# Mixture stage of a gated transformer kernel: the list of token numbers from one-hot products, and rows fetched by it, in place of a scatter

## The chip, the cores and the metric

The kernel runs on one core of a Trainium2 chip. The metric is the device time of one execution in microseconds (us); lower is better. Runs of this kernel agree within about 0.1%, so a change of 0.2% or more can be told from none.

## The reference

Four layers act on `x` of 64 x 64 tokens of 128 numbers each (4096 tokens). Each layer adds an attention over a second sequence and a feed-forward part, both scaled by tanh gates. The change lies in the last feed-forward part, a mixture of experts:

```
x = layernorm(x) into this part; T = 4096 tokens
scores = sigmoid(x @ gate_weight.T)                 # 32 experts in 4 groups of 8
sc = scores + gate_bias
the 2 best groups by the sum of their 2 best sc; in them the 6 best experts
tw = chosen scores / their sum * 0.2
routed = sum over chosen e of tw_e * (silu(x @ w_gate_e) * (x @ w_up_e)) @ w_down_e
shared = (silu(x @ sg) * (x @ su)) @ sd
anchor = the same form for one of 16 local groups, set by the best expert, times 0.1
out = x_before + tanh(g) * (routed + shared + anchor)
```

Each token uses 2 of 4 groups, so there are 6 pairs of groups. Tokens are sorted by pair, so that a tile of 128 tokens needs the weights of 2 groups only. Sorted lists are padded to whole tiles: 32 tiles of tokens become 37 (`MIX_TILES`).

## The kernel before

All engines run programs written out by hand, and meet by semaphores. The program has nine parts; each engine passes from part to part when all four compute engines have finished the last one. The mixture is part 9, class `Mixture`.

**Head of the stage.** `stats` and `normalise` (DVE, with POOL for the inverse root) make normalised tokens in 8 groups of 4 tiles; PE transposes them (`turn_tokens`) and multiplies with the gate (`logits`, L1951). POOL copies the tokens into `rows` (in `arena_b`), one row of 180 numbers for each token: x, 48 shares, rstd, shift, token number. `choose` (DVE) finds the pair of groups, then marks it (`mark`); PE counts the marks (`places`); DVE goes on, in the same function, from L2203 with candidates (`max`, L2212) and from L2216 with the shares `w`, down to L2246. `slots` (L2253 on) turns counts into a slot for each token and an owner pair for each sorted tile. `split_weights` splits the expert weights (`k.w3`) into a high and a low part for products in three passes.

**The scatter.** POOL waits for the slots and issues 32 indirect DMAs (L2384), one for each tile of 128 tokens, that write the rows to `mixed_dram` in sorted order. That buffer had been filled with a blank row (token number out of bounds) in the first part (L2735), for the padding. SP waits for all 32 and loads the sorted rows in 4 chunks (L2401) to `arena_b`.

**The tile loop.** For each sorted tile j of 37 there are three turns u = 3j + n: n = 0 for the shared and anchor experts, n = 1 and 2 for the two groups. In turn u PE runs `up(u)` (products, L1987 to L1989, in three passes), `turn(u-1)` (transposes of the hidden values, L2009 to L2014), `down(u-2)` (L2024 to L2031). ACT runs `silu(u)` (L2085, L2086, L2090) behind `up(u)`, `turned(u-1)` (L2098 to L2101), and, in turns with n = 1, `normalise(j+2)` (L2076), which needs tile j+2's row. DVE runs `weigh(u)`: a product with the shares (L2319 to L2328), then a product with the SiLU (L2333); in turns with n = 1 also `x_split(j+1)`; in turns with n = 2 `finish(j-1)` (L2341), the sum with x, which signals `m_Y`. POOL waits for `m_Y` of tile j and writes the 128 results to their tokens with an indirect DMA (L2389). Each engine works in the order of its program.

Of the kernel before, what the change touches and what calls it, by code (L numbers as in the profile page):

```python
# [16 lines left out]
F32 = mybir.dt.float32  # L17
# [1279 lines left out]
def expert_constants():  # L1297
# [12 lines left out]
    SORT_W(c, "first32")[:] = E3 - np.arange(E3)[None]  # L1310
    SORT_W(c, "token")[:] = row[:, None] * TILES + np.arange(TILES)[None]
# [575 lines left out]
class Mixture:  # L1887
# [9 lines left out]
    CHUNK, RING = 10, 4  # L1897

    def __init__(self, k):
        self.k = k  # L1900
        n, u = MIX_TILES, 3 * MIX_TILES
        self.s, self.past = k.signals(
            {x: GROUPS for x in ("stats", "rstd", "xn", "lnT", "hT", "logits", "m_rows")}
            | {"m_exp": 1, "m_chosen": 1, "counts": 1, "kept": 1, "places": 1, "slots": 1, "owner": 1, "m_sent": 16 * TILES,
               "m_tables": 16, "wsplit": 4, "m_first": 1}
            | {x: n for x in ("m_xn", "m_x", "m_Y")} | {x: u for x in ("up", "silu", "hid", "pT", "hidT", "m_down")}
            | {f"in{i}": 16 for i in range(len(self.chunks()))}
            | {f"back{i}": 16 * len(range(i, n, self.RING)) for i in range(self.RING)})
        self.gate = ATT_W(k.att_w, "gate3")

    def chunks(self):
        return [(a, min(a + self.CHUNK, MIX_TILES)) for a in range(0, MIX_TILES, self.CHUNK)]
# [13 lines left out]
    def sorted(self, j, name):  # L1926
        return MIX_COLS(self.k.arena_b[:, j * MIX_ROW:(j + 1) * MIX_ROW], name)
# [8 lines left out]
    def tensor(self, pe):  # L1936
# [18 lines left out]
        def places():  # L1955
# [4 lines left out]
            for half in range(2):  # L1960
# [11 lines left out]
                .then_inc(s["places"], 1)  # L1972

# [66 lines left out]
        places()  # L2040
        pe.wait_ge(k.loaded["f3"], 16 * k.loads["f3"])
# [17 lines left out]
    def scalar(self, act):  # L2059
# [10 lines left out]
        def normalise(j):  # L2070
            if j % self.CHUNK == 0:
                i = j // self.CHUNK
                act.wait_ge(s[f"in{i}"], past[f"in{i}"] + 16)
# [41 lines left out]
    def vector(self, dve):  # L2115
# [44 lines left out]
        def choose():  # L2160
# [5 lines left out]
            dve.tensor_tensor(rows[:, :, MIX_COLS.at["shift"][0]], self.at("shift"), self.at("rstd"), ALU.mult)  # L2166
            dve.tensor_copy(rows[:, :, MIX_COLS.at["id"][0]].bitcast(I32), self.table("token"))
# [34 lines left out]
            dve.drain().then_inc(s["m_chosen"], 1)  # L2202
            dve.tensor_scalar(self.at("top"), self.at("groups"), 1.0, -LOW, ALU.subtract, ALU.mult)  # L2203
# [10 lines left out]

            lead = self.by_tile("a")
# [6 lines left out]
            for t in range(TILES):  # L2222
# [11 lines left out]
            w = rows[:, :, MIX_COLS.at["w"][0]:MIX_COLS.at["w"][1]].rearrange("p t (q e) -> p t q e", q=G3)  # L2234
# [12 lines left out]
                              each(share, [P, TILES, G3, 8]), ALU.mult)  # L2247

        def slots():
# [21 lines left out]
            dve.tensor_copy(self.at("slot").bitcast(I32), self.at("best")).then_inc(s["slots"], 1)  # L2271
# [18 lines left out]
                .then_inc(s["owner"], 1)  # L2290

# [18 lines left out]
        def weigh(j, n, pair):  # L2310
# [3 lines left out]
            w_at = j * MIX_ROW + MIX_COLS.at["w"][0]  # L2314
# [29 lines left out]
        dve.wait_ge(s["m_tables"], past["m_tables"] + 16)  # L2344
# [5 lines left out]
        choose()  # L2350
        slots()
        dve.wait_ge(k.loaded["f3"], 16 * k.loads["f3"])
# [17 lines left out]
    def gpsimd(self, pool):  # L2370
        k, s, past = self.k, self.s, self.past
        rows = self.rows()
        for g in range(GROUPS):
# [4 lines left out]
            pool.tensor_copy(rows[:, at, 0:D], k.X[:, at, :]).then_inc(s["m_rows"], 1)  # L2378
        slot = self.at("slot").bitcast(I32)
        pool.wait_ge(k.s_blank, 16 * len(self.chunks()))  # L2380
        pool.wait_ge(s["m_rows"], past["m_rows"] + GROUPS)
        pool.wait_ge(s["slots"], past["slots"] + 1)
        for t in range(TILES):
            pool.indirect_dma_start(k.mixed_dram, bass.IndirectOffsetOnAxis(slot[:, t:t + 1], 0), rows[:, t, :], None)\  # L2384
                .then_inc(s["m_sent"], 16)
        for j in range(MIX_TILES):
            i = j % self.RING
            pool.wait_ge(s["m_Y"], past["m_Y"] + j + 1)
            pool.indirect_dma_start(k.out_rows, bass.IndirectOffsetOnAxis(self.sorted(j, "id").bitcast(I32), 0),  # L2389
                                    self.at(f"out{i}"), None, bounds_check=B * S - 1, oob_is_err=False)\  # L2390
                .then_inc(s[f"back{i}"], 16)
# [4 lines left out]
    def sync(self, sp):  # L2396
        k, s, past = self.k, self.s, self.past
        sp.dma_start(self.at("sort"), k.ins["sort"]).then_inc(s["m_tables"], 16)
        sp.wait_ge(s["m_sent"], past["m_sent"] + 16 * TILES)
        for i, (a, b) in enumerate(self.chunks()):  # L2400
            sp.dma_start(k.arena_b[:, a * MIX_ROW:b * MIX_ROW].rearrange("p (j d) -> p j d", d=MIX_ROW),  # L2401
                         k.mixed_dram[a * P:b * P, :].rearrange("(j p) d -> p j d", p=P)).then_inc(s[f"in{i}"], 16)
# [51 lines left out]
def kernel_inputs(a):  # L2454
# [66 lines left out]
    for g in range(G3):  # L2521
# [15 lines left out]
                  ("start", SLOT_TILES + 1), ("ones", P), ("first32", E3), ("token", TILES)])  # L2537
# [3 lines left out]
MIX_COLS = Columns([("x", D), ("w", G3 * 12), ("rstd", 1), ("shift", 1), ("id", 1), ("none", 1)])  # L2541
MIX_ROW = MIX_COLS.width
F3_COLS = MIX_UP + (G3 * 5 + 1) * P
# [38 lines left out]
                  + [(n, MIX_TILES) for n in ("owned", "third", "fifth", "one", "two")]  # L2582
# [3 lines left out]
class Kernel:  # L2586


    def __init__(self, nc, ins, out, ctx):
# [95 lines left out]
        self.s_cleared, self.s_blank = self.sem("cleared"), self.sem("blank")  # L2685
        self.mixed_dram = nc.dram_tensor("mixed_dram", (MIX_TILES * P, MIX_ROW), F32).ap()
# [38 lines left out]
    def load_late(self, sp, n):  # L2725

        if n == 0:
# [6 lines left out]
            for a, b in self.program[8].chunks():  # L2734
                sp.dma_start(self.mixed_dram[a * P:b * P, :].rearrange("(j p) d -> p j d", p=P),  # L2735
# [105 lines left out]
```

## Time and profile before

| what | value |
|---|---|
| median of 3 runs | 1877.93 us (1876.59 to 1878.63) |
| profiled execution, its own time | 1875.38 us |
| span of its instructions | 1873.5 us |
| busy: PE, PE weight loads | 76%, 55% |
| busy: DVE, ACT, POOL | 62%, 39%, 35% |
| mixture stage | 1434 to 1873.5 us of the span |

PE is TensorE, PEld its weight loads, DVE VectorE, ACT ScalarE, POOL GpSimd, SP SyncE; a q behind a name means the engine's queue. A row of the order of time gives start, duration, engine, line, operation, output<-input, shapes and count; in brackets, how long the engine idled before and what ended that. PEclk is the granted clock of TensorE as a share of 2.4 GHz.

### The profile page before, as it was taken

What the parts mean: (1) busy time and instruction counts of PE and PEld (TensorE: products, weight loads), DVE (VectorE), ACT (ScalarE), POOL (GpSimd) and SP (SyncE); (2) the same over time, 40 slices, a digit from 0 to 9 for tenths busy, and PEclk for the clock granted to TensorE, in tenths of its full rate; (3) what the DMA queues carried; (4) which work ended last, traced back from release to release, by engine and by line L of the source; (5) the groups of instructions that cost most, each with busy time, mean ns of one, the idle gap of its engine ahead of it and who ended that gap; (6) DMA issues with size and microseconds to landing.
All of it is one profiled execution on the core that took longest, in us unless ns stands there. A gap on an engine that the chain in (4) does not pass through costs nothing.

```text
span 1873.5 us, 38334 instructions
## 1 busy us (share of the span) xinstructions
PE 1423.9 (76%) x12649; PEld 1028.0 (55%) x12649; DVE 1152.5 (62%) x3088; ACT 739.1 (39%) x1494; POOL 655.2 (35%) x771
## 2 busy tenths in 40 slices
PE   5999588894429947997259559987996306999997
PEld 2666255554416624666259335554665305888886
DVE  4777476774335526877236476876887873666664
ACT  2655144342115524663047332334663002444443
POOL 3332133322755534442444215653342052111111
PEclk9999699996559977997579787997998557999999
DMA  2049700000112231240031220000000013000000
GB/s 106 17 109 305 220 1 2 1 2 15 54 58 81 79 66 35 52 190 23 30 84 33 79 60 1 1 1 24 19 8 11 1 46 93 8 7 10 10 10 8
DMA packets 83612, 91.71 MB, mean 49 GB/s; under 512 B 7730, under 2 KB 69819, under 8 KB 82400
## 3 DMA queue, kind: packets, MB, share of 16 engines
q1 hardware_dynamic: 71808, 66.83, 12.2%
q0 software_dynamic: 11616, 22.44, 4.4%
q8 instruction: 110, 1.80, 0.4%
q14 instruction: 78, 0.64, 0.1%
HBM read 46.02 MB, written 44.46 MB: 48 GB/s over the span
## 4 chain that ended last, share of the span: by engine, by line
PE 52%; DVE 17%; POOL 9%; issue 8%; DVEq 6%; ACT 3%; DMA 3%; POOLq 1%; SPq 0%; ACTq 0%
PE psum L225 4%; PE psum L954 4%; PE psum L2031 4%; PE psum L213 3%; PE psum L201 3%; PE psum L1988 3%; PE psum L1987 3%; PE psum L1989 3%; PE psum L252 2%; POOL region_dram L1248 2%; DVE psum L439 2%; DVEq L438 2%; PE psum L1397 2%; PE psum L270 2%; PE psum L1405 2%
## 5 line engine op out<-in xcount | busy, mean ns | idle before, releaser
L368 ACT ACTIVATE work<-psum 128x1024 f32<-128x1024 f32 x128 | 131.3, 1026 | 152.1 <-DVE psum L439 151.0
L561 POOL TENSOR_SCALAR work<-work,const,zero 128x512 f32<-128x512 f32 x240 | 186.9, 812 | 0.0
L437 DVE TENSOR_REDUCE top<-psum 128x16 f32<-128x1024 f32 x128 | 156.1, 1219 | 42.8 <-PE psum L201 42.8
L361 ACT ACTIVATE work<-psum 128x512 f32<-128x512 f32 x256 | 138.9, 595 | 99.8 <-PE psum L213 99.5
L439 DVE TENSOR_TENSOR psum<-psum,top 128x1024 f32<-128x1024 f32 x128 | 157.8, 1233 | 9.9 <-issue 0.4
L225 PEld LDWEIGHTS psum<-Vblk,work 128*64 128x64 f32 x4096 | 130.2, 138 | 41.7 <-issue 22.5
L201 PE MATMUL psum<-work 64*64 64x512 f32 x1024 | 148.4, 653 | 5.2 <-issue 3.2
L225 PE MATMUL psum<-Vblk,work 128*64 128x64 f32 x4096 | 146.4, 224 | 5.4 <-DVE work L451 5.3
L213 PEld LDWEIGHTS psum<-const,work 128*128 128x128 f32 x1024 | 116.4, 143 | 60.7 <-issue 49.3
L622 POOL TENSOR_TENSOR rstd<-veps,minus_half 128x4 f32<-128x4 f32 x54 | 54.7, 1012 | 246.3 <-DVE veps L615 245.6
L213 PE MATMUL psum<-const,work 128*128 128x128 f32 x1024 | 139.4, 280 | 0.0
L2389 POOL DMA_INDIRECT out_dram<-work,arena_b x37 | 36.3, 981 | 274.1 <-DVE work L2341 272.3
L1987 PE MATMUL psum<-f_high,hx_high 128*128 (+1 forms) x259 | 99.5, 384 | 1.1 <-DVEq L112 1.1
L558 POOL TENSOR_TENSOR gate<-gate 128x1 f32<-128x1 f32 x32 | 6.9, 216 | 266.3 <-ACT work L346 163.2
L1261 POOL DMA_INDIRECT parts_dram<-work x71 | 69.4, 978 | 65.6 <-DVEq L1203 43.4
L1988 PE MATMUL psum<-f_low,hx_high 128*128 (+1 forms) x259 | 90.7, 350 | 0.0
L1989 PE MATMUL psum<-f_high,hx_low 128*128 (+1 forms) x259 | 90.5, 350 | 0.0
L2090 ACT ACTIVATE work<-psum 128x512 f32<-128x512 f32 x74 | 44.2, 597 | 112.0 <-PE psum L1989 112.0
L449 DVE RECIPROCAL rsum<-psum 128x16 f32<-128x16 f32 x128 | 32.3, 253 | 79.4 <-PE psum L225 79.3
L2328 DVE TENSOR_TENSOR work<-psum,arena_b 128x512 f32<-128x512 f32 x74 | 51.2, 692 | 46.7 <-PE psum L1989 46.0
L2333 DVE TENSOR_TENSOR work<-work 128x512 f32<-128x512 f32 (+1 forms) x111 | 69.4, 625 | 16.1 <-issue 0.5
L2031 PE MATMUL psum<-arena_a,work 128*128 x592 | 78.2, 275 | 0.0
(416 smaller groups left out, 3345.6 us busy)
## 6 DMA issues: line engine op xcount, KB each, us to landing
region_dram<-X SPq DMA_DIRECT2D x16, 1152.0 KB, 12.6
work<-ctx_t_dram SPq DMA_DIRECT2D x32, 256.0 KB, 2.9
work<-region_dram SPq DMA_DIRECT2D x71, 72.0 KB, 1.9
X<-parts_dram POOLq DMA_DIRECT2D x16, 256.0 KB, 5.6
arena_b<-f_w_dram SPq DMA_DIRECT2D x2, 2048.0 KB, 11.8
arena_a<-f_w_dram SPq DMA_DIRECT2D x2, 1984.0 KB, 21.1
arena_a<-f_w_dram SPq DMA_DIRECT2D x2, 1536.0 KB, 12.9
mixed_dram<-blank SPq DMA_DIRECT2D x3, 900.0 KB, 10.5
```

The source lines that it names most:

```text
L201: last = pe.matmul(k.bank[2 * (c % 2) + n][b * S:(b + 1) * S, :], k.QT[gp][rows, at:at + S], k.Kblk[gp][rows, 2 * c + b, :, :], start=not ...
L213: last = pe.transpose(k.bank[4 + half][:, p * P:(p + 1) * P], k.probs[c % 2][:, at:at + P], ident)
L225: last = pe.matmul(k.bank[6][b * S:(b + 1) * S, p * S:(p + 1) * S], k.PT[c % 2][:, p * P + b * S:p * P + (b + 1) * S], k.Vblk[gp][:, at:at ...
L361: act.activation(k.PT[c % 2][:, half * GT:(half + 1) * GT], k.bank[4 + half][:, :], ACT.Copy).then_inc(s["PT"], 1)
L368: act.activation(k.probs[c % 2][:, :].rearrange("p (h n) -> p h n", h=H), k.scores[c % 2], ACT.Exp).then_inc(s["exp"], 1)
L437: dve.tensor_reduce(top, sc, AX_X, ALU.max)
L439: dve.tensor_tensor(sc, sc, top.unsqueeze(2).broadcast_to([P, H, S]), ALU.subtract).then_inc(s["shifted"], 1)
L561: last = pool.tensor_scalar(k.Kblk[gp][:, :, h, :], src, CONST(k.const, "head")[:, h:h + 1], k.zero[:, 0:1], ALU.mult, ALU.add)
L1987: pe.matmul(out, x[0], k.w3_parts[0][:, bass.ds(at, cols)], start=True, stop=False)
L1988: pe.matmul(out, x[0], k.w3_parts[1][:, bass.ds(at, cols)], start=False, stop=False)
L1989: return pe.matmul(out, x[1], k.w3_parts[0][:, bass.ds(at, cols)], start=False, stop=True)
L2031: last = pe.matmul(out, hidT[:, f * P:(f + 1) * P], k.w3d[:, bass.ds((pair[n - 1] * 5 + f) * P, P)], start=False, stop=(n == 2 and f == 3))
```

## The change

The rows are not scattered. They are stored to DRAM in token order by one plain DMA (rows of 136 numbers: 5 unused, x, rstd, shift, and a place for the token number that nothing writes); the shares go to a second buffer (48 numbers for each token), also by a plain DMA.

The list of token numbers in sorted order is made by PE. A slot is split into a tile number and a row in the tile. For each of the 32 tiles of tokens, `in_row` holds a one-hot mark of the row (128 x 128) and `in_tile` a one-hot mark of the sorted tile (128 x 37), times the token number less 2^20. Their 32 products (`numbers`) accumulate in one PSUM bank; DVE adds 2^20 (`ids`), so that empty slots hold a number out of bounds.

POOL then fetches for each sorted tile its 128 rows (`fetch`) and its 128 shares (`fetch_share`) with bounded indirect DMAs, into rings of 6 and 3 tiles. Four rows and three shares are fetched ahead; then, for each tile j, POOL waits for `m_Y`, writes the results, fetches the shares of j+3 and the rows of j+4. `normalise` (ACT) waits for the row's fetch tile by tile, `weigh` (DVE) for the shares'.

On DVE the order becomes: choose, candidates, slots (with the marks), shares, split. DVE no longer waits for the tables at the start of the stage, but in `choose`. The blank fill in the first part is gone, and the table of constants has 128 columns more.

```diff
-    CHUNK, RING = 10, 4
+    RING, SHARES, READ = 4, 3, 6
+    FETCHED = ("back4", "back5", "sent", "m_sent")
+    NONE = float(1 << 20)
     def __init__(self, k):
         self.k = k
         n, u = MIX_TILES, 3 * MIX_TILES
+        self.shares_at = TILES * MIX_ROW
+        self.share_at = self.shares_at + TILES * MIX_W
+        self.sorted_at = self.share_at + self.SHARES * MIX_W
+        self.tile_at = self.sorted_at + self.READ * MIX_ROW
         self.s, self.past = k.signals(
             {x: GROUPS for x in ("stats", "rstd", "xn", "lnT", "hT", "logits", "m_rows")}
-            | {"m_exp": 1, "m_chosen": 1, "counts": 1, "kept": 1, "places": 1, "slots": 1, "owner": 1, "m_sent": 16 * TILES,
-               "m_tables": 16, "wsplit": 4, "m_first": 1}
+            | {"m_exp": 1, "m_chosen": 1, "counts": 1, "kept": 1, "places": 1, "slots": 1, "owner": 1,
+               "m_tables": 16, "wsplit": 4, "m_first": 1, "m_w": 1, "m_wout": 16, "m_cols": 1, "m_stored": 16, "m_places": 4, "m_numbers": 1,
+               "m_ids": 1}
+            | {x: 16 * len(range(i, n, len(self.FETCHED))) for i, x in enumerate(self.FETCHED)}
+            | {f"g_sent{i}": 16 * len(range(i, n, self.SHARES)) for i in range(self.SHARES)}
             | {x: n for x in ("m_xn", "m_x", "m_Y")} | {x: u for x in ("up", "silu", "hid", "pT", "hidT", "m_down")}
-            | {f"in{i}": 16 for i in range(len(self.chunks()))}
             | {f"back{i}": 16 * len(range(i, n, self.RING)) for i in range(self.RING)})
         self.gate = ATT_W(k.att_w, "gate3")
-    def chunks(self):
-        return [(a, min(a + self.CHUNK, MIX_TILES)) for a in range(0, MIX_TILES, self.CHUNK)]
+    def fetched(self, eng, j):
+        x = self.FETCHED[j % len(self.FETCHED)]
+        eng.wait_ge(self.s[x], self.past[x] + 16 * (j // len(self.FETCHED) + 1))
+    def in_tile(self):
+        return self.k.arena_b[:, self.tile_at:self.tile_at + TILES * MIX_TILES].rearrange("p (t j) -> p t j", t=TILES)
+    def in_row(self, q):
+        at = MIX_BUF.at["silu30"][0] + q * 8 * P
+        return self.k.work[:, at:at + 8 * P].rearrange("p (t n) -> p t n", t=8)
+    def ids(self, j):
+        return self.at("ids").bitcast(I32)[:, j:j + 1]
...
-        return MIX_COLS(self.k.arena_b[:, j * MIX_ROW:(j + 1) * MIX_ROW], name)
+        at = self.sorted_at + j % self.READ * MIX_ROW
+        return MIX_COLS(self.k.arena_b[:, at:at + MIX_ROW], name)
+    def shares(self):
+        return self.k.arena_b[:, self.shares_at:self.share_at].rearrange("p (t w) -> p t w", t=TILES)
+    def share(self, j):
+        at = self.share_at + j % self.SHARES * MIX_W
+        return self.k.arena_b[:, at:at + MIX_W]
...
+        def numbers():
+            for t in range(TILES):
+                if t % 8 == 0:
+                    pe.wait_ge(s["m_places"], past["m_places"] + t // 8 + 1)
+                last = pe.matmul(k.bank[7][:, 0:MIX_TILES], self.in_row(t // 8)[:, t % 8, :], self.in_tile()[:, t, :],
+                                 start=(t == 0), stop=(t == TILES - 1))
+            last.then_inc(s["m_numbers"], 1)
...
         places()
+        numbers()
         pe.wait_ge(k.loaded["f3"], 16 * k.loads["f3"])
...
         def normalise(j):
-            if j % self.CHUNK == 0:
-                i = j // self.CHUNK
-                act.wait_ge(s[f"in{i}"], past[f"in{i}"] + 16)
+            self.fetched(act, j)
...
-            dve.tensor_tensor(rows[:, :, MIX_COLS.at["shift"][0]], self.at("shift"), self.at("rstd"), ALU.mult)
-            dve.tensor_copy(rows[:, :, MIX_COLS.at["id"][0]].bitcast(I32), self.table("token"))
+            dve.tensor_tensor(rows[:, :, MIX_COLS.at["shift"][0]], self.at("shift"), self.at("rstd"), ALU.mult)\
+                .then_inc(s["m_cols"], 1)
+            dve.wait_ge(s["m_tables"], past["m_tables"] + 16)
...
-            w = rows[:, :, MIX_COLS.at["w"][0]:MIX_COLS.at["w"][1]].rearrange("p t (q e) -> p t q e", q=G3)
+            w = self.shares().rearrange("p t (q e) -> p t q e", q=G3)
...
-            dve.tensor_copy(self.at("slot").bitcast(I32), self.at("best")).then_inc(s["slots"], 1)
+            slot, low = self.at("slot").bitcast(I32), self.at("most")
+            dve.tensor_copy(slot, self.at("best"))
+            dve.drain()
+            dve.tensor_scalar(slot, slot, P - 1, None, ALU.bitwise_and)
+            dve.drain()
+            dve.tensor_copy(low, slot)
+            dve.drain()
+            dve.tensor_tensor(self.at("best"), self.at("best"), low, ALU.subtract)
+            dve.tensor_scalar(self.at("veps"), self.table("token"), self.NONE, None, ALU.subtract)
+            dve.drain()
+            shape = [P, TILES, MIX_TILES]
+            dve.tensor_tensor(self.in_tile(), self.at("best").unsqueeze(2).broadcast_to(shape),
+                              self.table("start")[:, 0:MIX_TILES].unsqueeze(1).broadcast_to(shape), ALU.is_equal)
+            dve.drain()
+            dve.tensor_tensor(self.in_tile(), self.in_tile(), self.at("veps").unsqueeze(2).broadcast_to(shape), ALU.mult)
+            for q in range(4):
+                dve.tensor_tensor(self.in_row(q), low[:, q * 8:(q + 1) * 8].unsqueeze(2).broadcast_to([P, 8, P]),
+                                  self.table("number").unsqueeze(1).broadcast_to([P, 8, P]), ALU.is_equal)\
+                    .then_inc(s["m_places"], 1)
             shape = [P, MIX_TILES, E1]
...
+            dve.wait_ge(s["m_numbers"], past["m_numbers"] + 1)
+            dve.tensor_scalar(self.at("ids").bitcast(I32), k.bank[7][:, 0:MIX_TILES], self.NONE, None, ALU.add)\
+                .then_inc(s["m_ids"], 1)
...
-            w_at = j * MIX_ROW + MIX_COLS.at["w"][0]
+            w_at = self.share_at + j % self.SHARES * MIX_W
+            if n == 0:
+                i = j % self.SHARES
+                dve.wait_ge(s[f"g_sent{i}"], past[f"g_sent{i}"] + 16 * (j // self.SHARES + 1))
...
-        dve.wait_ge(s["m_tables"], past["m_tables"] + 16)
         stats(0)
         for g in range(GROUPS):
             if g < GROUPS - 1:
                 stats(g + 1)
             normalise(g)
         choose()
+        candidates()
         slots()
+        shares()
...
-            pool.tensor_copy(rows[:, at, 0:D], k.X[:, at, :]).then_inc(s["m_rows"], 1)
-        slot = self.at("slot").bitcast(I32)
-        pool.wait_ge(k.s_blank, 16 * len(self.chunks()))
-        pool.wait_ge(s["m_rows"], past["m_rows"] + GROUPS)
-        pool.wait_ge(s["slots"], past["slots"] + 1)
-        for t in range(TILES):
-            pool.indirect_dma_start(k.mixed_dram, bass.IndirectOffsetOnAxis(slot[:, t:t + 1], 0), rows[:, t, :], None)\
-                .then_inc(s["m_sent"], 16)
+            pool.tensor_copy(rows[:, at, MIX_COLS.at["x"][0]:MIX_COLS.at["x"][1]], k.X[:, at, :]).then_inc(s["m_rows"], 1)
+        pool.memset(k.arena_b[:, self.share_at:self.sorted_at + self.READ * MIX_ROW], 0.0)
+        pool.drain()
+        def fetch(j):
+            pool.indirect_dma_start(k.arena_b[:, self.sorted_at + j % self.READ * MIX_ROW:][:, 0:MIX_ROW], None, k.mixed_rows,
+                                    bass.IndirectOffsetOnAxis(self.ids(j), 0), bounds_check=B * S - 1, oob_is_err=False)\
+                .then_inc(s[self.FETCHED[j % len(self.FETCHED)]], 16)
+        def fetch_share(j):
+            pool.indirect_dma_start(self.share(j), None, k.share_rows, bass.IndirectOffsetOnAxis(self.ids(j), 0),
+                                    bounds_check=B * S - 1, oob_is_err=False).then_inc(s[f"g_sent{j % self.SHARES}"], 16)
+        pool.wait_ge(s["m_stored"], past["m_stored"] + 16)
+        pool.wait_ge(s["m_ids"], past["m_ids"] + 1)
+        for j in range(4):
+            fetch(j)
+        pool.wait_ge(s["m_wout"], past["m_wout"] + 16)
+        for j in range(3):
+            fetch_share(j)
         for j in range(MIX_TILES):
             i = j % self.RING
             pool.wait_ge(s["m_Y"], past["m_Y"] + j + 1)
-            pool.indirect_dma_start(k.out_rows, bass.IndirectOffsetOnAxis(self.sorted(j, "id").bitcast(I32), 0),
-                                    self.at(f"out{i}"), None, bounds_check=B * S - 1, oob_is_err=False)\
-                .then_inc(s[f"back{i}"], 16)
+            pool.indirect_dma_start(k.out_rows, bass.IndirectOffsetOnAxis(self.ids(j), 0), self.at(f"out{i}"), None,
+                                    bounds_check=B * S - 1, oob_is_err=False).then_inc(s[f"back{i}"], 16)
+            if j + 3 < MIX_TILES:
+                fetch_share(j + 3)
+            if j + 4 < MIX_TILES:
+                fetch(j + 4)
...
-        sp.wait_ge(s["m_sent"], past["m_sent"] + 16 * TILES)
-        for i, (a, b) in enumerate(self.chunks()):
-            sp.dma_start(k.arena_b[:, a * MIX_ROW:b * MIX_ROW].rearrange("p (j d) -> p j d", d=MIX_ROW),
-                         k.mixed_dram[a * P:b * P, :].rearrange("(j p) d -> p j d", p=P)).then_inc(s[f"in{i}"], 16)
+        sp.wait_ge(s["m_rows"], past["m_rows"] + GROUPS)
+        sp.wait_ge(s["m_cols"], past["m_cols"] + 1)
+        sp.dma_start(k.mixed_dram, self.rows()).then_inc(s["m_stored"], 16)
+        sp.wait_ge(s["m_w"], past["m_w"] + 1)
+        sp.dma_start(k.share_dram, self.shares()).then_inc(s["m_wout"], 16)
...
-MIX_COLS = Columns([("x", D), ("w", G3 * 12), ("rstd", 1), ("shift", 1), ("id", 1), ("none", 1)])
+MIX_COLS = Columns([("none", 5), ("x", D), ("rstd", 1), ("shift", 1), ("id", 1)])
 MIX_ROW = MIX_COLS.width
+MIX_W = G3 * 12
...
-        self.mixed_dram = nc.dram_tensor("mixed_dram", (MIX_TILES * P, MIX_ROW), F32).ap()
+        self.s_cleared = self.sem("cleared")
+        self.mixed_dram = nc.dram_tensor("mixed_dram", (P, TILES, MIX_ROW), F32).ap()
+        self.mixed_rows = self.mixed_dram.rearrange("p t w -> (p t) w")
+        self.share_dram = nc.dram_tensor("share_dram", (P, TILES, MIX_W), F32).ap()
+        self.share_rows = self.share_dram.rearrange("p t w -> (p t) w")
...
-            for a, b in self.program[8].chunks():
-                sp.dma_start(self.mixed_dram[a * P:b * P, :].rearrange("(j p) d -> p j d", p=P),
-                             self.blank.unsqueeze(1).broadcast_to([P, b - a, MIX_ROW])).then_inc(self.s_blank, 16)
```


## Rows read from the trace of the kernel before

**Rows 1.** Stretches of head and loop: busy PE, PEld, DVE, ACT, POOL; PEclk; DMA share.
```profile
1495.00:1562.00 67.00, 0.00 (x0) 0.00 (x0) 37.02 (x131) 0.00 (x0) 31.88 (x32) 0.50 0.19 60
1600.00:1664.00 64.00, 64.00 (x442) 56.67 (x441) 38.83 (x97) 28.18 (x72) 7.85 (x8) 1.00 0.03 9
```

**Rows 2.** Order of time, entry: start, us, engine line op, out<-in, count [idle before <-releaser].
```profile
1434.09 0.33 SPq L2398 DMA_DIRECT2D work<-sort_dram  x1
1437.41 0.68 DVE L2121 BATCH_NORM_STATS2 bn<-X 128x6 f32<-128x128 f32 x3 [3.39 <-DMA work<-sort_dram]
```

**Rows 3.** Order of time: the counts, the shares' first operation, the slots.
```profile
1493.52 0.57 PE L1971 MATMUL psum<-work 128*128 128x8 f32 x2
1493.81 1.23 DVE L2216 TENSOR_TENSOR work<-work 128x1024 f32<-128x1024 f32 x1
...
1510.82 0.16 DVE L2253 TENSOR_SCALAR work<-psum 128x8 int32<-128x8 f32 x1
1511.06 0.17 DVE L2255 TENSOR_SCALAR work<-work 128x8 int32<-128x8 int32 x1
...
1513.05 0.42 DVE L2269 TENSOR_REDUCE work<-work 128x32 f32<-128x256 f32 x1
...
1513.63 0.46 DVE L2275 TENSOR_TENSOR work<-work 128x296 f32<-128x296 f32 x1
```

**Rows 4.** The line of the scatters: shortest/median/longest in ns, first and last start.
```profile
L2384 POOL DMA_INDIRECT mixed_dram<-arena_b,work x32: 956/960/1172, 1514.5 to 1554.9; - x32
...
DMA to landing us min/median/max: 2.3/2.4/2.7
```

**Rows 5.** Order of time: ACT's first normalisations, PE's first transpose and first product.
```profile
1562.35 0.88 ACT L2076 ACTIVATE work<-arena_b 128x128 f32<-128x128 f32 x2 [71.89 <-DMA arena_b<-mixed_dram]
...
1562.98 0.45 PE L1976 MATMUL psum<-const,work 128*128 128x128 f32 x1 [68.89 <-ACT work L2076]
...
1564.51 0.47 PE L1987 MATMUL psum<-f_high,hx_high 128*128 128x128 f32 x1 [1.08 <-DVEq L112]
```

**Rows 6.** Order of time: first and last of the 36 instructions that split the weights.
```profile
1515.81 0.42 DVE L107 TENSOR_SCALAR work<-arena_a 128x512 int32<-128x512 int32 x1
...
1536.14 0.31 DVE L111 CAST f_high<-work 128x288 fp32r<-128x288 f32 x1
```

**Rows 7.** Order of time: the gate's last 16 products.
```profile
1461.04 3.46 PE L1951 MATMUL psum<-att_w,hT 128*128 128x32 f32 x16
```

**Rows 8.** DMA issues: names, queue, count, KB each, median us from issue to landing.
```profile
work<-region_dram SPq DMA_DIRECT2D x71, 72.0 KB, 1.9
...
arena_b<-mixed_dram SPq DMA_DIRECT2D x3, 900.0 KB, 6.3
```

**Rows 9.** Order of time in the tile loop, from one tile's sum (L2341) to the next.
```profile
1581.29 0.28 DVE L2341 TENSOR_TENSOR work<-psum,arena_b 128x128 f32<-128x128 f32 x1
...
1582.39 0.38 ACT L2086 ACTIVATE work<-psum 128x256 f32<-128x256 f32 x1
1582.39 0.99 POOL L2389 DMA_INDIRECT out_dram<-work,arena_b  x1 [26.53 <-DVE work L2341]
...
1582.88 0.28 DVE L2319 TENSOR_SCALAR work<-psum,gates 128x64 f32<-128x64 f32 x1 [1.31 <-ACT work L2086]
...
1585.91 0.49 ACT L2076 ACTIVATE work<-arena_b 128x128 f32<-128x128 f32 x1
...
1587.73 0.60 ACT L2090 ACTIVATE work<-psum 128x512 f32<-128x512 f32 x1 [1.34 <-PE psum L1989]
...
1588.68 0.69 DVE L2333 TENSOR_TENSOR work<-work 128x512 f32<-128x512 f32 x1
1589.29 0.29 DVE L2341 TENSOR_TENSOR work<-psum,arena_b 128x128 f32<-128x128 f32 x1
```

**Rows 10.** Order of time in the gated stage: a bounded indirect DMA directly behind another.
```profile
644.97 0.98 POOL L1261 DMA_INDIRECT parts_dram<-work  x1 [0.30 <-issue]
```

**Rows 11.** Line L1248, scatters of the gated stage (64 of 576-byte rows): landing.
```profile
DMA to landing us min/median/max: 2.3/2.3/3.4
```

More of the change, by code:

```diff
@@ L1310, in expert_constants @@
     SORT_W(c, "first32")[:] = E3 - np.arange(E3)[None]
+    SORT_W(c, "number")[:] = row[None]
     SORT_W(c, "token")[:] = row[:, None] * TILES + np.arange(TILES)[None]
@@ L2202, in choose, with candidates @@
             dve.drain().then_inc(s["m_chosen"], 1)
+        def candidates():
+            sc, gs = self.at("sc"), self.by_tile("top")
             dve.tensor_scalar(self.at("top"), self.at("groups"), 1.0, -LOW, ALU.subtract, ALU.mult)
@@ L2213, in choose, with shares @@
             dve.drain()
+        def shares():
+            cand, t8 = self.by_tile("cand"), self.by_tile("t8")
             lead = self.by_tile("a")
@@ L2246, in choose @@
             dve.tensor_tensor(w[:, :, :, 0:8], self.at("sc").rearrange("p (t q e) -> p t q e", t=TILES, q=G3),
-                              each(share, [P, TILES, G3, 8]), ALU.mult)
+                              each(share, [P, TILES, G3, 8]), ALU.mult).then_inc(s["m_w"], 1)
         def slots():
@@ L2536 @@
 SORT_W = Columns([("before", P), ("earlier0", TILES * E1), ("earlier1", TILES * E1), ("same", E1), ("first", E1),
-                  ("start", SLOT_TILES + 1), ("ones", P), ("first32", E3), ("token", TILES)])
+                  ("start", SLOT_TILES + 1), ("ones", P), ("first32", E3), ("token", TILES), ("number", P)])
 MIX_TILES = TILES + 5
@@ L2581 @@
                   + [(n, TILES) for n in ("veps", "rstd", "shift", "best", "most", "slot")]
-                  + [(n, MIX_TILES) for n in ("owned", "third", "fifth", "one", "two")]
+                  + [(n, MIX_TILES) for n in ("owned", "third", "fifth", "one", "two", "ids")]
                   + [(n, E1) for n in ("whole", "padded", "ends", "base")])
@@ L2684, in __init__ @@
         self.x_rows = self.x_dram.rearrange("p t d -> (p t) d")
-        self.s_cleared, self.s_blank = self.sem("cleared"), self.sem("blank")
-        self.mixed_dram = nc.dram_tensor("mixed_dram", (MIX_TILES * P, MIX_ROW), F32).ap()
+        self.s_cleared = self.sem("cleared")
[3 more added lines that the diff above has]
+        self.share_rows = self.share_dram.rearrange("p t w -> (p t) w")
         self.out_rows = out.rearrange("p t d -> (p t) d")
```

## Prediction

> **What bounds the kernel now.** I read the busy shares of the page first, then the stretches of the last stage, then its waits, its chain and its order of time. The stage (the mixture) has two halves. In its tile loop PE is busy for all of every stretch at full granted clock, while DVE, ACT and POOL have room: PE sets the period there. Ahead of the loop PE does nothing for 67 us, and its granted clock stands at half, 1.2 GHz [rows 1]. So the reader is to see a loop whose bound is PE, and a head in which PE only waits; whatever shortens the head is gained in full, and whatever makes another engine's turn in the loop longer than PE's is lost 33 times.
>
> In the head three things follow one another. At entry DVE idles 3.39 us for the load of the tables [rows 2]. Then DVE chooses experts, weighs them (from L2216 to L2253: 1510.82 - 1493.81 = 17.0 us) and computes slots [rows 3]. Then POOL issues 32 scatters from 1514.5 to 1554.9, one every 1.3 us, the last lands, four chunk loads follow [rows 4], and PE has its first transpose at 1562.98, after 68.89 us of idle time, and the first product at 1564.51 [rows 5]. DVE meanwhile splits the weights, 1515.81 to 1536.14 + 0.31 = 1536.45 [rows 6], and is done 26 us before anyone asks. The scatter, not DVE, ends last.
>
> **The head after the change, in times of the trace before.** With the scatter gone the end is DVE's: what is late next is the split, which now comes after longer slots and after the shares.
> - Entry: the tables are awaited later, in the choice, long after their landing. Of the 3.39 us some 0.1 stays for handing over: -3.3 us. The drops of all later times by it are put in at the end.
> - Slots begin when the counts are there, 1493.52 + 0.57 = 1494.1. Their old part up to the sum takes 1510.82 to 1513.05 + 0.42, 2.65 us [rows 3]: 1496.75.
> - Four small new steps (copy, AND, copy, subtract beside the token offset) at the pitch of 1510.82 to 1511.06 [rows 3], 0.25 us, and 0.1 for the fifth instruction: 1.1 us, 1497.85.
> - Two new operations on 32x37 = 1184 columns. L2216 does 1024 in 1.23 us [rows 3], so 1.42 each: 1500.7.
> - Four new ones on 1024 columns, 1.23 each: 1501.9 for the first, 1505.6 for the last. Then the owner arithmetic as it was, 1513.63 to 1515.81 [rows 3, 6], 2.2 us: 1507.8.
> - PE's 32 new products hold 128x128 weights and 37 columns. The nearest row is the gate, 16 products of 32 columns in 3.46 us at the half clock, 0.216 each [rows 7]: 6.9 us from 1501.9, so 1508.8. DVE, which converts the list, waits 1.0 us for it and needs 0.2: 1509.1. At the full clock PE would need half, the last quarter of marks would set 1506.5, and that wait would be nothing (-1.0). At twice the row, +6.9. I take the row, since the granted clock is half on both sides of this stretch [rows 1].
> - Shares, 17.0 us as before: 1526.1. Split, 20.6 us: 1546.7. First transpose to first product 1564.51 - 1562.98 = 1.5 [rows 5]: 1548.2 against 1564.51, -16.3 us. With the entry, **-19.6 us**.
>
> Hidden, and so at nothing: the store of the rows, and the first four fetches, which run under shares and split (they need to be there at 1546.7, and are issued from 1509.9 at 1.3 us each). The store of the shares begins at 1526.1; a 900 KB load took 6.3 us [rows 8], and the share fetches follow by about 1533 to 1537, some 12 us before DVE's first weighing; if it took that much longer, each further us would count. The blanking of the old buffer, four transfers, goes from the first stage's SP queue; behind it only expert weights and regions wait, which are used stages later; nothing gained. POOL's clearing of the ring runs while DVE works. The table grows by 128 columns, behind 25 us of work.
>
> **The loop after the change.** The old loop has all rows in SBUF. The new one fetches tile j+4 only after tile j's sum is ready (m_Y), and on POOL the fetch queues behind the scatter of j and the share fetch of j+3. ACT's normalisation of j+4 waits for it, and ACT works in order: the next SiLU is queued behind the waiting normalisation, the product with the share (L2333) waits for that SiLU, and the sum of tile j+1 (L2341) stands behind L2333 on DVE. So there is a new ring from one sum to the next, once per tile:
> - sum's end 1581.29 + 0.28 = 1581.57 to POOL's start 1582.39: 0.82 [rows 9]
> - two indirect DMAs ahead of the fetch, 0.98 + 0.30 each [rows 10]: 2.56
> - the fetch from issue to landing: L
> - normalisation 0.49, of which its successor on ACT overlaps 0.1 (two in a row took 0.88 [rows 5]): 0.40; SiLU 0.60; ACT to DVE, 1582.39 + 0.38 to 1582.88, 0.11; L2333 to the end of the sum, 1588.68 to 1589.29 + 0.29, 0.90 [rows 9]
>
> Together 5.39 + L. PE's period is 1589.29 - 1581.29 = 8.00 [rows 9]. The ring is hidden up to **L = 2.6 us**; beyond it each us costs 33 us, for the fetches of tiles 4 to 36.
>
> No gather is in this trace. Below, the scatters of 720-byte rows land in 2.3 us at least, 2.4 in the median, 2.7 at most, of which POOL's own 0.96 [rows 4]. A plain load of 72 KB, about the size of one fetch (128 rows of 544 bytes), lands in 1.9 from SP [rows 8], whose issue is shorter. Above, the slowest scatter of another stage took 3.4 [rows 11]. I take 2.5, the scatter's median and a little for reading memory in scattered rows: the ring is 7.9, just inside 8.0, no loss. At 2.7 it costs 3 us, at 3.4 it costs 26. The shares are not in the ring: tile 3's is issued at 1582.39 + 1.28 = 1583.67 and first used one period after 1582.88 [rows 9], 7.2 us later.
>
> Against it stands a neighbour effect. Under the split, DVE's SBUF operations ran beside the scatters, which took 0.956 to 1.172 us [rows 4]: at worst 0.2 more. The Trainium skill, "SBUF — State Buffer", section "Who interferes with whom", is harsher: a VectorE instruction with two SBUF inputs and a GpSimd instruction that reads SBUF exclude each other, and the later one waits for the whole of the earlier. By that rule a fetch that meets L2333 waits up to the whole of it. By the row the ring would be 8.1 and the loss 3 us.
>
> **The sum.** The profiled execution took 1875.38 us with a span of 1873.5, 2.55 below the median of 1877.93. Span 1873.5 - 19.6 = 1853.9, its time 1855.8, and for the median **1858.3**.
>
> **Rivals.**
> - A, forecast, 0.58: DVE ends the head last, the ring stays inside PE's period. 1856 to 1862.
> - B, 0.24: the gather lands in 2.6 to 3.1 us. For it: the margin is 0.1 us. Against it: the load of 72 KB. At 2.8 the ring is 8.2, +6.3 us: 1865; at 3.1, +16: 1875.
> - C, the other side, 0.07: the gather lands later than 3.2 us; from there 33 x (L - 2.6) exceeds the 19.6 gained. At the 3.4 of [rows 11], 8.79 per tile, +26: 1884, slower. For it: random rows, behind two other DMAs on one queue. Against it: 32 scatters in a row landed in 2.7 at most [rows 4].
> - D, 0.05: every fetch waits for the 0.69 of L2333 [rows 9] on DVE. Ring 5.39 + 2.5 + 0.69 = 8.58, +19 us: 1877, no change. Against it the 0.2 of [rows 4]. (This is the rule cited from the Trainium skill's SBUF page above.)
> - E, 0.06: the head is better than the sum, since the half clock rises during the 32 products (-1.0) and the split runs without POOL beside it (-1 to -2): 1854 to 1856.
>
> Half of B lies under 1866. From 1854 to 1873 are A, E and most of B: 0.85 or so. A change under 0.2% (3.8 us) can hardly be told from none here. Faster by more than that: A, E and nearly all of B, 0.86; within: the end of B, and D, 0.06; slower: 0.08.
>
> **What would show it.** Right: DVE's first statistics about 0.1 us after the stage's entry; PE's 32 products in about 7 us, ending about 1 us after DVE's owner arithmetic; DVE busy from there to the end of the split, and PE's first product within 2 us behind it, near 1545 on the new clock; ACT's normalisation ending a wait on a gather of 2.5 us, about 1.5 us later than before relative to PE, and no wait of PE on DVE in the loop; sums 8.0 us apart. Wrong: sums more than 8.1 us apart and waits of L2333 on ACT and of PE on L2333, with the gather's landing over 2.6; or PE's first product held by something other than the split, such as the share fetch or the fetch of tile 0.

## The result, and the profile after

| | median, us | runs | ratio to before, 95% interval |
|---|---|---|---|
| before | 1877.52 | 1876.59 to 1879.62, 6 runs | |
| after | 1871.23 | 1867.9 to 1872.96, 6 runs | 0.9963, 0.9951 to 0.9976 |

The change gained 6.3 us where 19.6 were forecast. Single runs spread more than the first three of the kernel before did: 17 later runs of it lie between 1874.12 and 1879.89 us, so a time from one run is told from another only when they are several us apart. The profiled execution after took 1867.9 us, its span 1866.1, 7.4 below before's 1873.5. The trace cuts the span into four pieces: up to VectorE's first BN_STATS2 of the stage, from there to the first product (head), to the last sum's start (loop), to the end (tail). Starts in us, worked out for all kernels from the rows of these lines:

| kernel | first statistics | first product | last sum | end | head | loop | tail |
|---|---|---|---|---|---|---|---|
| before | 1437.41 | 1564.51 | 1864.20 | 1873.50 | 127.10 | 299.69 | 9.30 |
| after | 1434.24 | 1551.31 | 1853.36 | 1866.11 | 117.07 | 302.05 | 12.75 |
| drain_each_tile | 1440.05 | 1557.10 | 1858.73 | 1862.87 | 117.05 | 301.63 | 4.14 |
| before_drain_each_tile | 1437.99 | 1565.02 | 1864.75 | 1869.09 | 127.02 | 299.74 | 4.34 |
| shares_ahead_of_list | 1438.42 | 1547.66 | 1849.81 | 1862.55 | 109.25 | 302.14 | 12.75 |
| gather_first | 1436.93 | 1553.95 | 1853.94 | 1866.69 | 117.02 | 299.98 | 12.76 |
| drain_ahead_of_gather | 1434.79 | 1551.86 | 1923.63 | 1927.92 | 117.07 | 371.77 | 4.29 |
| no_share_gather | 1436.54 | 1553.58 | 1853.61 | 1863.59 | 117.04 | 300.03 | 9.97 |
| list_twice | 1434.63 | 1565.34 | 1868.76 | 1881.51 | 130.71 | 303.43 | 12.75 |
| tables_waited_at_entry | 1439.41 | 1556.69 | 1857.51 | 1870.26 | 117.28 | 300.81 | 12.76 |
| three_edits | 1438.78 | 1548.04 | 1847.48 | 1851.34 | 109.26 | 299.44 | 3.86 |
| drains_in_all_stages | 1423.54 | 1532.82 | 1833.08 | 1836.94 | 109.28 | 300.26 | 3.85 |

Where the stage starts moves by some 5 us from run to run, from the stages ahead of it; head and tail repeat to 0.1 to 0.2 us, so effects there are read from the pieces. The loop repeats less well where its waits are the changed kernel's: 300.8 to 303.4 in five kernels with the same order of transfers. From before to after, the first product comes 13.2 us earlier, the loop is 2.4 longer, the tail 3.45 longer: -7.4.

Entry and head after, in order of time (start, length, engine line, [idle before <-releaser]); these answer to [rows 2, 3, 5, 6, 7]:
```profile
1434.18 0.33 SPq L2483 DMA_DIRECT2D work<-sort_dram  x1
1434.24 0.87 DVE L2158 BATCH_NORM_STATS2 bn<-X 128x6 f32<-128x128 f32 x4
...
1490.99 0.17 DVE L2298 TENSOR_SCALAR work<-psum 128x8 int32<-128x8 f32 x1 [0.40 <-PE psum L2000]
...
1497.62 4.62 DVE L2332 TENSOR_TENSOR work<-work 128x1024 f32<-128x1024 f32 x4
...
1498.89 13.87 PE L2008 MATMUL psum<-arena_b,work 128*128 128x37 f32 x64 [7.93 <-DVE work L2332]
...
1504.50 0.20 DVE L2352 SCALAR_TENSOR_TENSOR work<-work 128x37 int32<-128x37 f32 x1
1512.80 0.20 DVE L2355 TENSOR_SCALAR work<-psum 128x37 int32<-128x37 f32 x1 [8.10 <-PE psum L2008]
1512.91 1.22 DVE L2261 TENSOR_TENSOR work<-work 128x1024 f32<-128x1024 f32 x1
...
1529.91 0.42 DVE L107 TENSOR_SCALAR work<-arena_a 128x512 int32<-128x512 int32 x1
...
1549.79 0.45 PE L2014 MATMUL psum<-const,work 128*128 128x128 f32 x1 [37.03 <-DVEq L112]
...
1551.31 0.48 PE L2025 MATMUL psum<-f_high,hx_high 128*128 128x128 f32 x1 [1.08 <-DVEq L112]
```
The reader is to see one long wait: VectorE stops for 8.10 us (L2355) for a PE group that counts **x64** for 32 products. The entry's idle time is gone. PE is released by VectorE's split (DVEq L112), not by a scatter or a load.

The stretches after, [rows 1]'s view (PE, PEld, DVE, ACT, POOL busy; PEclk; DMA share; GB/s):
```profile
1485.00:1549.00 64.00, 18.64 (x78) 17.60 (x78) 50.26 (x179) 2.65 (x4) 7.39 (x7) 0.50 0.05 16
1600.00:1664.00 64.00, 63.98 (x441) 56.42 (x439) 38.95 (x96) 27.77 (x72) 24.89 (x24) 1.00 0.09 18
```
The head is now VectorE's, 50 of 64 us, and PE's granted clock there is 0.50, its 1.2 GHz level. In the loop POOL has three times the work that it had.

One turn of the loop after, answering to [rows 9]:
```profile
1665.59 0.28 DVE L2410 TENSOR_TENSOR work<-psum,arena_b 128x128 f32<-128x128 f32 x1
...
1666.70 1.02 POOL L2471 DMA_INDIRECT out_dram<-work  x1 [4.73 <-DVE work L2410]
...
1668.03 1.02 POOL L2458 DMA_INDIRECT arena_b<-share_dram,work  x1 [0.31 <-issue]
...
1669.36 1.00 POOL L2453 DMA_INDIRECT arena_b<-mixed_dram,work  x1 [0.30 <-issue]
...
1671.94 0.49 ACT L2113 ACTIVATE work<-arena_b 128x128 f32<-128x128 f32 x1 [2.19 <-DMA arena_b<-mixed_dram,work]
1672.34 0.58 ACT L2127 ACTIVATE work<-psum 128x512 f32<-128x512 f32 x1
1672.95 0.69 DVE L2402 TENSOR_TENSOR work<-work 128x512 f32<-128x512 f32 x1 [0.69 <-ACT work L2127]
1673.56 0.28 DVE L2410 TENSOR_TENSOR work<-psum,arena_b 128x128 f32<-128x128 f32 x1
```
From one sum's end, 1665.87, to the next's, 1673.84, every instant is in the ring that the prediction drew: 0.83 to POOL, 2.66 for two issues, 2.58 for the gather, 0.40, 0.61 and 0.89. The parts beside the gather make 5.39, as predicted. The gather's line, and the loop's waits (us in total, times, longest):
```profile
L2453 POOL DMA_INDIRECT arena_b<-mixed_dram,work x37: 997/1002/1252, 1513.9 to 1830.6; - x37
...
DMA to landing us min/median/max: 2.1/2.6/3.0
```
```profile
ACT work L2113 <- DMA arena_b<-mixed_dram,work: 73.0, 33, 2.6
...
DVE work L2402 <- ACT work L2127: 23.0, 32, 1.1
```
L was taken as 2.5 and is 2.6 in the median, the threshold itself; single gathers reach 3.0. The Trainium skill, "DMA: Bandwidth & Descriptors", section "Anatomy of one DMA — SWDGE (gpsimd) path", fits 2.0 us and bytes over 436e3 to such a transfer, an estimate of 2.2 us for these 70 KB; the trace has 2.6, and the trace decides.

The last instruction of POOL in the stage, a DRAIN on whose signal the kernel's end waits, before and then after (ns min/median/max, start):
```profile
L2451 POOLq DRAIN  x1: 5689/5689/5689, 1867.4 to 1867.4; - x1
```
```profile
L2537 POOLq DRAIN  x1: 9119/9119/9119, 1856.6 to 1856.6; - x1
```
It is 3.43 us longer, nearly all of the tail's growth of 3.45, with nothing left to compute. A drain is not counted as busy here, so the groups of busy instructions don't show it; it is seen when the last busy instruction is set against the span's end.

### The profile page after: what moved, and what is told of

The parts are those of the page before. It is cut to its first block, busy times and chain, and to the rows that moved or that the text cites. A ratio compares the mean times of both kernels' runs of the same rounds, so it can differ in the third digit from the quotient of the medians.

```text
span 1866.1 us, 38621 instructions
## 1 busy us (share of the span) xinstructions
PE 1442.0 (77%) x12713; PEld 1042.5 (56%) x12713; DVE 1159.6 (62%) x3098; ACT 739.7 (40%) x1494; POOL 701.9 (38%) x814
## 4 chain that ended last, share of the span: by engine, by line
PE 42%; DVE 18%; issue 11%; POOL 9%; DVEq 7%; DMA 6%; ACT 4%; POOLq 1%; SPq 0%; ACTq 0%
PE psum L225 4%; DMA arena_b<-mixed_dram,work 4%; PE psum L954 4%; PE psum L213 3%; PE psum L201 3%; PE psum L252 2%; POOL region_dram L1248 2%; DVE psum L439 2%; DVEq L438 2%; PE psum L1398 2%; PE psum L1406 2%; PE psum L270 2%; PE psum L969 2%; POOL sorted_dram L1640 2%; POOL arena_b L2458 2%
## 5 line engine op out<-in xcount | busy, mean ns | idle before, releaser
L361 ACT ACTIVATE work<-psum 128x512 f32<-128x512 f32 x256 | 138.6, 595 | 101.7 <-PE psum L213 101.5
L2471 POOL DMA_INDIRECT out_dram<-work x37 | 37.8, 1021 | 190.5 <-DVE work L2410 188.7
L2402 DVE TENSOR_TENSOR work<-work 128x512 f32<-128x512 f32 (+1 forms) x111 | 69.6, 627 | 35.3 <-ACT work L2127 23.0
L954 PE MATMUL psum<-arena_a,work 128*128 x142 | 78.2, 633 | 0.0
L2069 PE MATMUL psum<-arena_a,work 128*128 x592 | 78.2, 275 | 0.0
```

Source lines behind the costliest of these rows:

```text
L361: act.activation(k.PT[c % 2][:, half * GT:(half + 1) * GT], k.bank[4 + half][:, :], ACT.Copy).then_inc(s["PT"], 1)
L954: pe.matmul(k.bank[2 + j % 2], self.at(f"xT{j % 2}"), k.arena_a[:, bass.ds(e * 2 * F0, 2 * F0)], start=True, stop=True).then_inc(s["up"], 1)
```

## Experiments

Each is the changed kernel with one edit, but for the second, which edits the kernel before, and the last two, which join edits. Diffs show added (+) and removed (-) lines; ... marks what is left out.

**drain_each_tile.** At the end of POOL's loop body:
```
+            if j + 1 < MIX_TILES:
+                pool.drain()
```


> The changed kernel with one addition: GpSimd drains its queue once in each tile of the Mixture's loop, behind its three indirect transfers, in time in which it idles (4.4 us a tile). Theory (the last drain's length grows with the indirect transfers that GpSimd has issued since its drain before: 69 gave 5.69 us, 111 gave 9.12 us, 0.08 each): the drain at the stage's end has one transfer behind it and takes 1.1 to 1.5 us in place of 9.12, the loop stays at 302 us, and the time falls by 7.6 to 8.0 us, from 1871.2 to about 1863.5. Rival (the last drain waits for the last stores, or its length follows all transfers of the stage, drained or not): the last drain keeps its 9 us, the time stays at 1871 +- 1. Second rival (a drain in the loop holds up the next gather): the loop grows by up to 1 us a tile, the time comes to 1880 or more.

1862.25 us median (5 runs), 0.9915 of before (0.9902 to 0.9928). The last drain, and then the 36 in the loop:
```profile
L2539 POOLq DRAIN  x1: 120/120/120, 1862.3 to 1862.3; - x1
```
```profile
L2478 POOLq DRAIN  x36: 2557/4542/5270, 1576.1 to 1856.8; - x36
```
The tail lost 8.6 us and the loop nothing. A drain directly behind a tile's transfers takes 2.6 to 5.3 us, in time in which POOL has nothing to do. By the order of the program, one transfer is issued between the last drain of the loop and the drain at the end, where 111 stood before it.

**before_drain_each_tile.** The kernel before, `pool.drain()` behind each tile's scatter but the last.

> The kernel before with the same addition: a drain of GpSimd behind each tile's scatter. Theory: its last drain falls from 5.69 to 1.1 to 1.5 us, the time by 4.2 to 4.6 us, from 1877.5 to about 1873.1; so of the 7.7 us that the same drains give the changed kernel, 3.4 us is what the change itself added to the tail. Rival: the last drain waits for something else and stays at 5.7 us, the time at 1877.5 +- 1.

1871.71 us (12 runs), 0.9971 (0.9962 to 0.9979); the tail went from 9.30 to 4.34. So before paid for its 69 transfers too, and the change's 42 more are what lengthened its tail.

**no_share_gather.**
```
-            if j + 3 < MIX_TILES:
-                fetch_share(j + 3)
...
```
VectorE then waits for shares only in the first three tiles.

> The changed kernel without the share gathers of the tiles from the fourth on (these tiles multiply by the shares of the first three, so the output is not the reference's): 77 indirect transfers in place of 111. Theory for the tail (the last drain counts transfers, 0.082 us each): it takes 6.3 us in place of 9.12. Rival (it goes by bytes, 192 of each 1248 B of a row gone): 7.8 us; second rival (fixed by the kind of the last transfer): 9.1. Theory for the loop (ring): one issue of 1.33 us less ahead of the gather, so the loop comes to 299.7 to 300.1 from 302.05. Rival (contention, in proportion to transfers): about 301.2.

1865.37 us (1 run). The last drain:
```profile
L2534 POOLq DRAIN  x1: 6342/6342/6342, 1856.8 to 1856.8; - x1
```
77 transfers, 6.34 us, against 6.3 by count and 7.8 by bytes: in this stage the drain goes by the count. The loop came to 300.03 as the ring said, and what is left of ACT's wait for the gather is short:
```profile
ACT work L2113 <- DMA arena_b<-mixed_dram,work: 10.6, 30, 0.6
```

**gather_first.** `fetch(j + 4)` moved ahead of the scatter, `fetch_share(j + 3)` left behind it.

> The changed kernel with GpSimd's three transfers of a tile in another order: the gather for the tile four ahead first, then the scatter of this tile, then the share gather. Theory (the loop's ring, from one tile's result through the gather and ScalarE's normalise to the next tile's result, is as long as the period, 5.4 + 2.6 us; the gather waits for two issues of 1.33 us): the ring is 2.66 us shorter, ScalarE's wait for the gather (33 times, 73 us in all) mostly disappears, the loop falls from 302.1 to 299.7 us, the time by 2.4 us to about 1868.8. Rival (the 2.4 us are contention of the added transfers with VectorE's or TensorE's operands, whatever their order): the loop stays at 302 +- 0.5, the time at 1871 +- 1.

1868.09 us (5 runs), 0.9956 (0.9943 to 0.9969). The loop is 299.98, before's, and ACT no longer waits for a gather at all, with as many transfers as after: so it is the order, not contention. The five kernels that keep the order, with nothing added or taken ahead of the gather, have loops of 300.8 to 303.4, the four with the shorter ring 299.4 to 300.3. So the loss of 2.4 us, read from one trace, is 1 to 4 by all of them.

**drain_ahead_of_gather.** `pool.drain()` between `fetch_share(j + 3)` and `fetch(j + 4)`.

> The changed kernel with GpSimd's drain of each tile put between the share gather and the gather for the tile four ahead, instead of behind all three. Theory (the ring of one tile, result to scatter to share gather to gather to ScalarE's normalise to the next result, sets the period as soon as it is longer than the 8.0 us of TensorE's work): the drain, some 3 us long as it waits for the two transfers ahead of it, is added to each period whole, which goes from 8.06 to about 11, the loop from 302 to about 400 us, the time to about 1960. Rival (gathers have a tile of slack, and the 2.4 us that the loop lost are contention): the loop stays under 310 us, and with the short drain at the end the time is under 1870.

1930.03 us (1 run), the loop 371.8. POOL's idle time ahead of the gather, 0.31 before, and ACT's wait in the loop's middle:
```profile
POOL arena_b L2453 <- issue: 65.0, 26, 3.7
...
ACT work L2113 <- DMA arena_b<-mixed_dram,work: 107.8, 26, 5.6
```
65.0 / 26 = 2.5 us where 0.3 stood; sums are 10.12 us apart where they were 8.06 (means of the first 34 gaps). 2.2 more ahead of the gather made 2.06 more of period: the ring passes it on nearly whole. The period was expected at about 11 and the time at about 1960; the wait ahead of the gather was shorter than the 3 us that the expectation added. The rival (a loop under 310 us) is out. With a drain behind the last scatter too, no transfer is left to the last drain, and it takes 0.05 us.

**shares_ahead_of_list.** VectorE's wait for the products and the conversion leave the end of `slots()`:
```
         slots()
         shares()
+        dve.wait_ge(s["m_numbers"], past["m_numbers"] + 1)
+        dve.tensor_scalar(self.at("ids").bitcast(I32), k.bank[7][:, 0:MIX_TILES], self.NONE, None, ALU.add)\
+            .then_inc(s["m_ids"], 1)
```


> The changed kernel with VectorE's wait for TensorE's 32 products, and the one conversion of their sums to token numbers behind it, moved from ahead of the shares to behind them. Theory (the 13.87 us of the products stand on the path only because VectorE waits 8.10 us for them with the shares still to do): VectorE does the shares (17.1 us) while TensorE multiplies, the wait is gone, the first product comes 8 us earlier (from 1551.3 to about 1543.2), the loop is unchanged and the time falls by 8 us to about 1863. Rival (the gathers, which now start about 9 us later against the split, land late for the first tile, or the shares run slower beside the products): the first product gains under 4 us, the time is 1867 or more.

1862.6 us (6 runs), 0.9919 (0.9904 to 0.9934), the head 7.8 shorter. In order of time:
```profile
1503.05 13.87 PE L2008 MATMUL psum<-arena_b,work 128*128 128x37 f32 x64 [7.93 <-DVE work L2332]
...
1508.77 1.22 DVE L2261 TENSOR_TENSOR work<-work 128x1024 f32<-128x1024 f32 x1
...
1525.78 0.19 DVE L2420 TENSOR_SCALAR work<-psum 128x37 int32<-128x37 f32 x1
```
The products take what they took; VectorE does the shares meanwhile and waits for nothing.

**list_twice.** In `numbers()`, the 32 products a second time.

> The changed kernel with TensorE's 32 products made twice, the second time over the first. Theory (each product is two instructions of 0.216 us, and VectorE waits for all of them ahead of the shares): 64 instructions more, 13.9 us more on the path, VectorE's wait goes from 8.10 to 22.0 us, the first product comes 130.9 us after the stage's first instruction of VectorE in place of 117.07, the loop and the tail are as they were. Rival (of the 13.87 us a part is the wait for the marks, eight products at a time, and a product costs the 0.216 us that the prediction took): 6.9 us more, the first product at 124.

1883.3 us (1 run), the head 130.71:
```profile
1499.26 27.52 PE L2009 MATMUL psum<-arena_b,work 128*128 128x37 f32 x128 [7.93 <-DVE work L2333]
1526.83 0.20 DVE L2356 TENSOR_SCALAR work<-psum 128x37 int32<-128x37 f32 x1 [21.75 <-PE psum L2009]
```
64 instructions more, 13.65 us more: 0.213 each, two to a product. The expected path came out within 0.3 us, and the rival's 124 is out.

**tables_waited_at_entry.** `dve.wait_ge(s["m_tables"], ...)` back ahead of `stats(0)`.

> The changed kernel with VectorE's wait for the stage's tables put back ahead of its first statistics, as in the kernel before. Theory (VectorE stands 3.3 us for a transfer that its statistics don't need): the first BN_STATS2 starts 3.2 to 3.4 us after SyncE's issue of the tables in place of 0.06, all behind it moves by as much, and from the first statistics on the stage takes the 117.07 us that it did. Rival (the statistics, begun early, only wait later, for GpSimd or for TensorE): from the first statistics to the first product it takes 113.8 us, and the entry gave nothing.

1872.05 us (1 run); a run of the kernel before beside it took 1872.2, so on this pair the total tells nothing and the pieces decide.
```profile
1435.64 0.33 SPq L2483 DMA_DIRECT2D work<-sort_dram  x1
1439.41 0.87 DVE L2158 BATCH_NORM_STATS2 bn<-X 128x6 f32<-128x128 f32 x4 [3.85 <-DMA work<-sort_dram]
```
3.77 us from the issue where after has 0.06 (this load was a little slower than before's 3.32), and the head behind it takes 117.28, as after. The entry's gain is real and is kept.

**three_edits** (shares first, gather first, drains up to the last tile but two).

> The changed kernel with three edits together: the wait for the list behind the shares, the gather first among a tile's transfers, and GpSimd's drain behind them in each tile but the last two. Theory: the three are in different stretches and add up: head 7.8 us shorter (117.07 to 109.3), loop 2.1 shorter (302.05 to 300.0), tail 8.6 to 9 shorter (12.75 to about 3.9), 18.6 us in all: about 1852.6. Rival (the drain behind the three holds the next tile's gather, as this now comes first): the loop is over 301 us, the time over 1854.

1851.63 us (5 runs), 0.9852 (0.9831 to 0.9873): 19.6 below after. Head -7.8, loop -2.6, tail -8.9, and in its loop ACT never waits for a gather.

**drains_in_all_stages.** With these, the gated stage's loop (the switch's likewise):
```
+        pool.drain()
         for j in range(PAIR_TILES):
...
+            if j in (20, 41, 62):
+                pool.drain()
```


> The three edits, and in the gated and the switch stage, which end in drains of 8.48 us (135 transfers) and 5.85 us (71), a drain behind the scatters and two or three in the tile loop (behind tiles 20, 41 and 62 of 71; 15 and 31 of 39). Theory: 8 and 7 transfers are left to the last drains, about 0.7 us each, so both stages end 12.9 us earlier together, and the time is about 1840. Rival (GpSimd has little idle time there, 0.5 to 1 us a tile, so a drain that lasts 3 us or more delays the stores, whose buffers are then free late): the stages lose as much in their loops as the end gains, the time is over 1848.

**1839.02 us** (5 runs), 0.9797 (0.978 to 0.9813). The gated stage's last drain before, and here:
```profile
L2451 POOLq DRAIN  x1: 8482/8482/8482, 681.1 to 681.1; - x1
```
```profile
L2545 POOLq DRAIN  x1: 697/697/697, 687.0 to 687.0; - x1
```
This version beats both kernels. In it the gated stage takes 250.6 us, where it took 258.4 to 259.0 in the eleven other traces, and the switch stage 174.0, where it took 179.1 to 181.0 (each from the end of the stage ahead to the end of its own last drain). The drains at the two ends are 7.8 and 5.2 us shorter, so the loops lost nothing.

## Why the prediction was wrong, step by step

- **Entry, -3.3**: right, shown by tables_waited_at_entry.
- **VectorE's new operations**: right in size: 1.39 each for 1184 columns (1.42 predicted), 4.62 for the four marks (4.9), shares to the split's start 17.0, split 19.75 (20.6). The rows fit rival E's reason for the last, at 0.8 us in place of 1 to 2: the split's four operations of L107 on 288 columns took 0.49 us in the mean beside before's scatters and 0.31 after, where only three share fetches fall into the split. No run tests it alone.
- **"PE's 32 new products ... 0.216 each: 6.9 us"**: the step that failed first. The row's x16 was read as 16 products; it is 16 instructions, and an fp32 product here is two. The trace before has it in the gate's whole line, 64 instructions for the 32 products of 32 tiles:
```profile
L1951 PE MATMUL psum<-att_w,hT x64: 261/401/402, 1445.7 to 1464.1; 128*128 128x32 f32 x64
```
  0.216 us an instruction held, but 64 of them take 13.87 us, and VectorE waits 8.10 instead of 1.0. This is the bound that the prediction gave as "at twice the row, +6.9" and put aside by looking at the clock, which was not the question. The Trainium skill, "FP8 and Floating Point Precision", section "TensorE Precision Notes", counts four passes for a true fp32 product. The trace has two instructions for each, and no run here shows how many passes an instruction makes. list_twice and shares_ahead_of_list show the cost of the products from both sides.
- **The loop, "no loss"**: the mechanism, the ring and its 5.39 were right, L was 2.6, not 2.5. At a margin of 0.1 us the spread of single gathers counts: 2.4 us. Rival B began here (at 2.6), with less loss than its range. gather_first, no_share_gather and drain_ahead_of_gather show the ring. Rival D did not show: each of the 33 gathers issued in the loop ran beside a product of L2402, VectorE's 0.69 (L2333 before), and took POOL 1.002 to 1.012 us to issue, so none waited for the whole of it.
- **The tail**: a missing step. The prediction's sum ends with the loop; it puts what comes behind the last tile at nothing, without naming it, though before's tail of 9.30 us held a drain of 5.69. The changed kernel issues 42 more indirect transfers, and its last drain is 3.43 us longer. drain_each_tile, before_drain_each_tile and no_share_gather show it.

Against the forecast of -19.6 stand +7.1 for VectorE's wait, +2.4 for the loop, +3.45 for the tail, and about -0.8 in the head where the split was faster: -7.45, measured -7.4 in the span. That 1871.2 still lies in the stretch from 1854 to 1873 is luck: rival B, which fills its upper part, has 2.4 of the 13 us, and the other two terms stood in no rival.

## What to carry to other kernels

Count instructions, not calls: a line's count beside the known number of its products says how many instructions one product is. A new ring whose length is within 0.1 us of the period is to be shortened by order before it is argued about: the transfer that the next tile waits for goes first. At the end of a stage, set the last busy instruction against the span's end; in these three stages a GpSimd that had issued many indirect transfers paid for them there, 5.7 to 9.1 us, and drains put where it idled took most of that away.

## What the runs showed of the hardware that had not been expected

GpSimd's last drain by the indirect transfers issued since its drain before, in the order of the program: none took 0.05 us, 1 took 0.12, 2 took 0.20, 7 took 0.62, 8 took 0.70, 69 took 5.69, 71 took 5.85, 77 took 6.34, 111 took 9.12. That is 0.08 us each, though the program had already waited for them to land. The gated stage's 135 took 8.48 us, where that rate gives about 11; why stays open, and so does what the drain does for each transfer.
